# A 32-batch decoder kernel: the opening block dissolved into the main loop, the last layer's factors composed among the steps of the first batches

**Trace summary.** How to read it: one execution, slowest core, us unless ns; L and a number is a source line. 1 busy time by engine, 2 the same in 40 slices (tenths; PEclk the granted TensorE clock), 3 DMA queues, 4 the chain that set the end, 5 groups by cost and what they waited for, 6 DMA issues and landing times.

```text
span 2546.2 us, 95561 instructions
## 1 busy us (share of the span) xinstructions
PE 2268.8 (89%) x40576; PEld 1851.9 (73%) x40576; DVE 1962.0 (77%) x6185; ACT 1450.1 (57%) x5093; POOL 373.3 (15%) x516
## 2 busy tenths in 40 slices
PE   6589999999999999999999999999999999999875
PEld 4467777777777777777777777777777777777763
DVE  3258888878888887788888878888888788888753
ACT  0346565656656565565656566656565665656531
POOL 0001111111111111111111111111111111111111
PEclk9589999999999999999999999999999999999986
DMA  6000000000000000000000000000000000000000
GB/s 271 2 6 8 9 9 8 9 5 8 8 9 9 8 9 5 8 8 9 9 9 9 8 4 8 9 9 9 8 9 5 8 8 9 9 8 8 3 6 3
DMA packets 29529, 35.73 MB, mean 14 GB/s; under 512 B 3240, under 2 KB 27824, under 8 KB 28464
## 3 DMA queue, kind: packets, MB, share of 16 engines
q1 hardware_dynamic: 29104, 29.62, 3.4%
HBM read 27.51 MB, written 2.10 MB: 12 GB/s over the span
## 4 chain that ended last, share of the span: by engine, by line
PE 50%; DVE 28%; ACT 15%; issue 4%; POOL 0%; POOLq 0%; DVEq 0%; ACTq 0%
PE ps L525 28%; PE ps L528 8%; ACT probs L1079 5%; PE ps L785 3%; DVE probsT L1322 3%; PE ps L869 3%; ACT probs L1064 3%; PE ps L917 2%; ACT ey L1004 2%; DVE x_rows L1186 2%; DVE small L1227 2%; PE ps L802 2%; DVE qk_v L1310 1%; DVE probs L1454 1%; DVE p L1229 1%
## 5 line engine op out<-in xcount | busy, mean ns | idle before, releaser
L1112 POOL TENSOR_TENSOR small<-small,weights 128x1 f32<-128x1 f32 x256 | 149.6, 584 | 1188.9 <-DVE small L1175 1188.9
L1027 ACT ACTIVATE probs<-ps,small 128x128 f32<-128x128 f32 x1024 | 286.1, 384 | 30.6 <-DVE small L1315 29.0
L1322 DVE COPY probsT<-ps 128x512 f32<-128x512 f32 x384 | 262.9, 685 | 34.9 <-PE ps L528 31.3
L528 PE MATMUL ps<-weights,probs 128*128 128x128 f32 x1536 | 256.1, 291 | 33.9 <-ACT probs L1027 16.2
L1315 DVE TENSOR_REDUCE small<-ps 128x4 f32<-128x512 f32 x384 | 254.0, 683 | 16.4 <-PE ps L869 8.8
L528 PEld LDWEIGHTS ps<-weights,probs 128*128 128x128 f32 x1536 | 179.5, 146 | 86.3 <-ACT probs L1027 44.7
L1123 POOL TENSOR_TENSOR probs<-probs,small 128x256 f32<-128x256 f32 x128 | 108.9, 851 | 875.9 <-DVE small L1451 875.9
L948 ACT COPY x_T<-ps 128x128 f32<-128x128 f32 x128 | 34.1, 267 | 300.9 <-PE ps L528 300.9
L1079 ACT ACTIVATE probs<-ps,small 128x128 f32<-128x128 f32 x512 | 181.6, 375 | 18.6 <-DVE small L1315 17.1
L525 PE MATMUL ps<-wz,ss 64*64 64x72 f32 x6144 | 158.2, 230 | 35.8 <-DVE wz L1269 35.6
L525 PEld LDWEIGHTS ps<-wz,ss 64*64 64x64 f32 x6144 | 131.1, 138 | 67.7 <-DVE wz L1269 49.1
(11 more groups left out here) (200 smaller groups left out, 5385.4 us busy)
## 6 DMA issues: line engine op xcount, KB each, us to landing
weights<-in_wpack SPq DMA_DIRECT2D x1, 5703.5 KB
fc_B<-in_b SPq DMA_DIRECT2D x2, 2048.0 KB, 13.4
fc_A<-in_a SPq DMA_DIRECT2D x2, 2048.0 KB, 23.1
x_in_rows<-in_x SPq DMA_DIRECT2D x32, 64.0 KB, 1.8
x_in_T<-in_xT SPq DMA_DIRECT2D x32, 64.0 KB, 1.8
ctx_T<-in_ctxT SPq DMA_DIRECT2D x32, 64.0 KB, 1.9
ctx_rows<-in_ctx SPq DMA_DIRECT2D x32, 64.0 KB, 1.9
mask_i<-in_mask SPq DMA_DIRECT2D x32, 64.0 KB, 2.0
```

The lines of the kernel that those rows point to most:

```text
L528: return nc.tensor.transpose(dst, src, ident)
L1027: ins = nc.scalar.activation(probs(s, g)[:, j], bank(s, SCORE_BANK[g], 128 * j, 128), ACT.Exp, bias=sm(s, "nb", 4 * g + j, 1), scale=-1.0)
L1112: nc.gpsimd.tensor_tensor(sm(s, out), sm(s, ve), w("mhalf"), ALU.pow).then_inc(sem(done, s), 1)
L1322: V.tensor_copy(probsT(s, n % 4).rearrange("p a b -> p (a b)"), bank(s, 2)).then_inc(sem("pT", s), 1)
```

**Old kernel.**

| what | before |
| --- | --- |
| time, median of 3 runs (lowest to highest) | 2554.89 us (2550.74 to 2559.74) |
| the profiled execution: time / span | 2548.0 us / 2546.2 us |
| granted TensorE clock, mean over the span | 0.948 |
| busy share of the span: TensorE / VectorE / ScalarE / GpSimd | 89% / 77% / 57% / 15% |
| chain that ended last: TensorE / VectorE / ScalarE | 50% / 28% / 15% |
| DMA moved | 35.73 MB, of which 17.24 MB in the first 60 us |

**Computes.**

```python
def _L1_ffn_ref(x, fc1_A, fc1_B, fc2_A, fc2_B, fc1_logits, fc2_logits):
    def _compose_weight(logits, A, B):   # A: (32, d_in, 64), B: (32, 64, d_out)
        vals, idx = jax.lax.top_k(logits, 32)
        w = jax.nn.softmax(vals / 1.0)
        return jnp.einsum('k,kir,kro->io', w, A[idx], B[idx])
    W1 = _compose_weight(fc1_logits, fc1_A, fc1_B)   # (128, 512)
    W2 = _compose_weight(fc2_logits, fc2_A, fc2_B)   # (512, 128)
    h = jax.nn.gelu(jnp.einsum('bsd,df->bsf', x, W1))
    return jnp.einsum('bsf,fd->bsd', h, W2)

x = _layernorm(x + _L0_attn_ref(x, ...))       # landmark (Nystrom) attention, 6 Newton steps
x = _layernorm(x + _L0_xattn_ref(x, ctx, ...))
x = _layernorm(x + _L0_ffn_ref(x, ...))        # top-1 of 8 experts
x = _layernorm(x + _L1_attn_ref(x, ...))
x = _layernorm(x + _L1_xattn_ref(x, ctx, ctx, mask, ...))
x = _layernorm(x + _L1_ffn_ref(x, ...))
```

**Change tried.** The opening block and its barrier are removed. The packed weights are reordered so that those of the landmark attention's start come first, and a load of these alone (849 columns, 0.43 MB) is issued right after batch 0's transposed input; the rest follows in three pieces, behind the first pair of factors. What the block did becomes a fourth stream of steps, `START`, with places among those of the first batches: 16 matmuls `f1.*` among the Newton steps of batch 0, 16 groups of 4 matmuls `f2.*` later. The two pairs of factors use the same buffers one after the other (5.2 MB, under lane 1's buffers), so the second pair is loaded after the first is composed, and lane 1's first use waits for the second composition. The scaling by the mix and the preparation of constants move from VectorE to GpSimd. The factor on the landmark attention's query weights is applied by ScalarE as the query leaves PSUM, once for every batch, instead of to the weights. The diff, cut to its core:

```diff
+    ("n_q", D), ("n_k", D), ("n_v", D), ("n_p", D), ("ident", 128), ("ones2", 128), ("ident2", M),
+    ("mask16", H), ("mhalf", 1),
...
+NW_FIRST = WCOL["mhalf"][0] + 1
...
+START = {
+    "sp": (
+        "load -1000.0000  factors 62.1304  "
+    ),
+    "pe": (
+        "f1.0 24.4354  f1.1 25.1258  f1.2 26.2722  f1.3 26.6386  f1.4 26.6400  f1.5 27.5664  f1.6 28.3508  "
+        "f1.7 30.1062  f1.8 35.1936  f1.9 36.2230  f1.10 38.3154  f1.11 40.8118  f1.12 46.0872  "
+        "f1.13 50.6546  f1.14 57.2710  f1.15 62.1294  f2.0 81.0288  f2.1 87.1288  f2.2 93.8804  "
+        "f2.3 98.8888  f2.4 101.0908  f2.5 102.8018  f2.6 109.2494  f2.7 111.0104  f2.8 114.8224  "
+        "f2.9 120.3384  f2.10 125.1028  f2.11 128.5934  f2.12 136.5768  f2.13 137.5838  f2.14 140.4564  "
+        "f2.15 143.7884  "
+    ),
+    "act": (
+        "mix -1000.0000  "
+    ),
+    "pool": (
+        "scale0 36.0000  prepare 40.0000  scale1 60.0000  "
+    ),
+    "dve": (
+        "clear -1000.0000  mix -999.0000  col -998.0000  f1 63.6294  f2 145.7884  "
+    ),
+}
...
-        with ExitStack() as pre:
-            A1 = sb("fc1_A", [128, 16, D], scope=pre)
-            B1 = sb("fc1_B", [128, 16, FF], scope=pre)
-            A2 = sb("fc2_A", [128, 16, FF], scope=pre)
-            B2 = sb("fc2_B", [128, 16, D], scope=pre)
...
-            @block.sync
-            def _(sp):
-                sp.dma_start(R[:], rows.to_broadcast([128, NR])).then_inc(rows_in, 16)
-                for n, (dst, src) in enumerate(((A1, a1), (B1, b1), (B2, b2w), (A2, a2))):
-                    for half in range(2):
-                        c = slice(8 * half, 8 * half + 8)
-                        sp.dma_start(dst[:, c], src[:, c]).then_inc(fc_in[n], 16)
-                sp.dma_start(xin[:], x[0]).then_inc(weights_in, 16)
-                sp.dma_start(xTin[:], xT[0]).then_inc(weights_in, 16)
-                sp.dma_start(W[:], wpack).then_inc(weights_in, 16)
-                sp.wait_ge(padded, 1)
-                sp.dma_start(b2s[0:EXPERTS], b2).then_inc(weights_in, 16)
-                sp.wait_ge(weights_in, 16 * 4)
-            @block.scalar
-            def _(act):
-                act.wait_ge(mix_max, 1)
-                for n in range(2):
-                    nc.scalar.activation(lw[:, n], row(f"l{n + 1}"), ACT.Exp, bias=tmp[:, 2 + n:3 + n],
-                                         accum_out=tmp[:, 4 + n:5 + n]).then_inc(mixed, 1)
...
-                for n, a in ((0, A1), (1, B2)):
-                    dve.wait_ge(fc_in[2 * n], 32)
-                    nc.vector.tensor_tensor(a[:], a[:], over(lcol[:, n], D), ALU.mult).then_inc(scaled, 1)
-                dve.wait_ge(weights_in, 16 * 4)
-                for g in range(TG):
-                    link(nc.vector.tensor_tensor(kaug[:, g], w("kpat"), w("kpos"), ALU.mult))
-                    link(nc.vector.tensor_scalar(kaug[:, g], kaug[:, g], w("x_rel", g, 1), None, ALU.mult))
-                for name, scale in (("n_q", SC8), ("x_q4", SC8), ("c_q", SC8), ("y_q", SC64), ("y_bq", SC64)):
-                    nc.vector.tensor_scalar(w(name), w(name), -scale, None, ALU.mult)
-                nc.vector.tensor_copy(ident_bf[:], ident)
-                nc.vector.tensor_scalar(dropped[0:EXPERTS], W[0:EXPERTS, WCOL["ident"][0]:WCOL["ident"][0] + EXPERTS].unsqueeze(2)
-                                        .to_broadcast([EXPERTS, EXPERTS, 128]), -1e30, None, ALU.mult)
-                nc.vector.tensor_copy(causal_bf[:], w("causal"))
-                dve.wait_ge(composed, 2)
-                nc.vector.tensor_copy(F1[:], PS[0][:, 0])
-                nc.vector.tensor_copy(F2[:], PS[0][:, 1].rearrange("p (f n) -> p f n", f=4))
-                dve.drain()
-            @block.tensor
-            def _(pe):
-                pe.wait_ge(scaled, 1)
-                pe.wait_ge(fc_in[1], 32)
-                for c in range(16):
-                    mm = nc.tensor.matmul(PS[0][:, 0], A1[:, c], B1[:, c], start=(c == 0), stop=(c == 15))
-                mm.then_inc(composed, 1)
-                pe.wait_ge(scaled, 2)
-                pe.wait_ge(fc_in[3], 32)
-                for f in range(4):
-                    for c in range(16):
-                        mm = nc.tensor.matmul(PS[0][:, 1, 128 * f:128 * f + 128],
-                                              A2[:, c, 128 * f:128 * f + 128], B2[:, c],
-                                              start=(c == 0), stop=(c == 15))
-                mm.then_inc(composed, 1)
-        nc.clear_and_free_semaphores(pre_sems)
-        nc.all_engine_barrier()
...
+        of_lane = [lane_buffers(0)]
+        with ExitStack() as factors:
+            fa = sb("fc_A", [128, 8192], scope=factors)
+            fb = sb("fc_B", [128, 2048], scope=factors)
+        of_lane.append(lane_buffers(1))
+        xs, xTs, x1, x1T, cs, cTs, ms, madd, qk, ka, k8, pp, pT, xbo, cn, xn, cnT, xnT = zip(*of_lane)
...
+    mixed = [(fb[:].rearrange("p (c d) -> p c d", c=16), a1, fa[:].rearrange("p (c f) -> p c f", c=16), b1),
+             (fb[:].rearrange("p (c d) -> p c d", c=16), b2w, fa[:].rearrange("p (c f) -> p c f", c=16), a2)]
...
+        if start is not None:
+            order += [(place, -1, 0, k, name) for k, (name, place) in enumerate(steps(START[engine]))]
...
+        def start():
+            sp.dma_start(xTin[:], xT[0]).then_inc(once("first_in"), 16)
+            sp.dma_start(W[:, 0:NW_FIRST], wpack[:, 0:NW_FIRST]).then_inc(once("first_in"), 16)
+            for n in range(2):
+                sp.dma_start(mix[:, n], rows[:, RCOL[f"l{n + 1}"][0]:RCOL[f"l{n + 1}"][0] + PRIM].to_broadcast([128, PRIM])
+                             ).then_inc(once("mix_in"), 16)
+            sp.dma_start(xin[:], x[0]).then_inc(once("first_in"), 16)
+            factor_loads(0)
+            third = (NW - NW_FIRST) // 3
+            for n in range(3):
+                c = slice(NW_FIRST + third * n, NW if n == 2 else NW_FIRST + third * (n + 1))
+                sp.dma_start(W[:, c], wpack[:, c]).then_inc(once("weights_in"), 16)
+            sp.dma_start(R[:], rows.to_broadcast([128, NR])).then_inc(once("weights_in"), 16)
+            sp.wait_ge(once("padded"), 1)
+            sp.dma_start(b2s[0:EXPERTS], b2).then_inc(once("weights_in"), 16)
+            yield "load"
+            sp.wait_ge(once("composed"), 1)
+            factor_loads(1)
+            yield "factors"
+        def factor_loads(n):
+            small, small_src, big, big_src = mixed[n]
+            sp.dma_start(small, small_src).then_inc(once("small_in"), 16)
+            for half in range(2):
+                c = slice(8 * half, 8 * half + 8)
+                sp.dma_start(big[:, c], big_src[:, c]).then_inc(once("factor_in"), 16)
         def rest(s):
+            if s.number == 1:
+                sp.wait_ge(once("composed"), 2)
             if s.turn:
                 sp.wait_ge(sem("proj", s), last_use("proj", s, 3))
             sp.dma_start(cTs[s][:], ctxT[s.number]).then_inc(sem("ctxT_in", s), 16)
@@ -512,7 +464,7 @@
             sp.dma_start(out[s.number], xs[s][:]).then_inc(stored[s], 16)
             yield "rf.ln"
 
-        run("sp", nystrom, rest)
+        run("sp", nystrom, rest, start)
...
+            else:
+                pe.wait_ge(once("first_in"), 16 * 3)
...
+                if s.number == 0:
+                    pe.wait_ge(once("weights_in"), 16 * 5)
+                    pe.wait_ge(once("prepared"), 1)
+                if s.number == 1:
+                    pe.wait_ge(once("ffn_w"), 2)
...
+            if s.number == 0:
+                pe.wait_ge(once("ffn_w"), 2)
...
-        run("pe", nystrom, rest)
+        def start():
+            small, _, big, _ = mixed[0]
+            pe.wait_ge(once("scaled"), 1)
+            pe.wait_ge(once("factor_in"), 16 * 2)
+            for c in range(16):
+                mm = mmul(PS[1][:, 0], small[:, c], big[:, c], start=(c == 0), stop=(c == 15))
+                if c == 15:
+                    mm.then_inc(once("composed"), 1)
+                yield f"f1.{c}"
+            pe.wait_ge(once("scaled"), 2)
+            pe.wait_ge(once("factor_in"), 16 * 4)
+            for f in range(4):
+                for c in range(16):
+                    mm = mmul(PS[1][:, 1, 128 * f:128 * f + 128], big[:, c, 128 * f:128 * f + 128], small[:, c],
+                              start=(c == 0), stop=(c == 15))
+                    if c % 4 == 3:
+                        if f == 3 and c == 15:
+                            mm.then_inc(once("composed"), 1)
+                        yield f"f2.{4 * f + c // 4}"
+        run("pe", nystrom, rest, start)
...
-            copy(q1[:], bank(s, 0, 0, 128)).then_inc(sem("n_qk", s), 1)
+            nc.scalar.mul(q1[:], bank(s, 0, 0, 128), -SC8).then_inc(sem("n_qk", s), 1)
...
+            if s.number == 1:
+                act.wait_ge(once("composed"), 2)
...
+        def start():
+            act.wait_ge(once("mix_max"), 1)
+            for n in range(2):
```

(116 more changed lines are left out.)

**After the run.** Change in run time: -1.3%.

| | before | after |
| --- | --- | --- |
| time, median of 4 runs each | 2552.89 us | 2521.65 us |
| ratio, 95% interval | | 0.987 [0.9836, 0.9904] |
| the profiled execution: time / span | 2548.0 / 2546.2 us | 2522.18 / 2520.2 us |
| granted TensorE clock, mean | 0.948 | 0.953 |
| DMA moved | 35.73 MB | 35.75 MB |

The kernel got 31.2 us faster by the medians. One of the four runs after was disturbed (2784.44 us at a mean granted clock of 0.739) and is left out of the ratio, though not of the median; the other three alone have a median of 2521.13 us.

What follows compares the result with a forecast made beforehand. TensorE was taken to set the steady-state pace, with the change acting only on the first 200 us. The sum was 2554.9 - 46.8 + 14 = 2522 us, predicted between 2505 and 2540 us.

Steps and rivals of the forecast that it cites:

- 14 us in the ramp: Batches 0 and 1: inserted compositions give back 8 us and 5 us, plus 1 us for stalls.
- The beginning: Start of the kernel: the loop begins at about 6 us instead of 52.77, removing 46.8 us.
- The first composition over batch 0: f1 matmuls in batch 0: most fit behind Newton steps; the first eight, where gaps are few, are charged 8 us.
- a fuller TensorE may raise it, so I add nothing: Ramp: granted clock of 0.55 and 0.80 doubles some inserted work, but fuller TensorE may raise it; 0 us added.
- The second composition over batch 1: Second factors' sixteen pieces of 0.9 us beside lane 0: a third is charged, 5 us.
- Stalls: Ramp: factor reload, GpSimd scaling and lane 1's waits taken as hidden, with 1 us for stalls.
- The reload of the factors: Between the two compositions: the reload of 5 MB is taken as hidden.
- The rival of the prediction: Ramp: all inserted matmuls in the chain at half clock, 63 us, giving 2571 us; slower by over 0.3%: chance 0.02.

**Why the prediction was right, and where its terms were off.**

The prediction took off 46.8 us for a loop that begins at about 6 us, gave back 14 us in the ramp and arrived at 2522 us; measured were 2521.65 us, 31.2 us less than before (ratio 0.987 [0.9836, 0.9904]). It started from 2554.9 us, the median of three runs, so the gain it foresaw was 32.8 us; with a fourth run the median before is 2552.89 us. The main cause is the one it named: the loop begins at 8.34 us instead of 52.77, because loads and compositions no longer stand ahead of it, and the ramp gives back 13.6 of these 44.4 us. That this is all of the gain was shown by putting the same steps ahead of the loop again, with everything else of the change kept: the kernel then took 2563.87 us, 1.0055 [1.0017, 1.0092] of the time before.

That the sum held so closely was luck: the misses of its terms, of up to 9 us, cancelled.

- **The beginning: 44.4 us removed, not 46.8.** I took the 5.97 us at which the row weights were usable as the time of the first loads. The first projection waits on one semaphore for three loads, and the last of them, the rows of x, was issued fifth and arrived only at 8.3 us. The projection doesn't read them, and the weights that it reads were in at about 4.7 us; what splitting the semaphore would give back wasn't tried.
- **The first composition over batch 0: about nothing, not 8 us.** The stretch in which the first seven matmuls stand grew by 4.1 us, as assumed in kind: there the chain has few gaps. (Another 0.7 us went ahead of them, where VectorE worked on the mix's columns before batch 0's query landmark; the prediction has no term for it.) The other nine, behind the matmul groups of the Newton steps, made those steps faster: 25.6 us from the first step to the sixth instead of 30.7. The step that failed is "a fuller TensorE may raise it, so I add nothing", said of the clock: it was worth 5 us. Before the change TensorE waits up to 1.9 us between Newton groups of 1.24 us and is granted 0.50 of its clock; with a 1.1 us matmul in nine of the ten gaps it is granted 1.00 and a group takes 0.73 us. With seven of these nine matmuls taken out the same stretch took 29.7 us at a granted clock of 0.58, and batch 2 began no earlier (162.6 against 163.0 us). The Trainium skill, "TensorE: Matmul & The Clock Gate", section "What's actually happening", says that a gate lets only part of the clock's pulses through and that it follows how busy the engine has been. The trace agrees, with these two levels.
- **The second composition over batch 1: 11.4 us, not 5.** I read 14.2 us of idle time in 126 to 200 us as room for two thirds of 14.5 us of work. There was almost none: in batch 1's stretch (first projection to that of batch 2) TensorE became busy for 12.6 us more and lost only 1.2 us of idle time. The matmuls stand at fixed points of the order, and the longest waits of the chain were mostly left standing: those for VectorE's `ey` were 2.1 us before and 2.4 after, those for ScalarE's `e` 1.4 and 1.8; one, for `k_landmarks`, fell from 1.9 to 0.2 us. With only 4 of the 64 matmuls the stretch was 69.9 us instead of 80.5, and the kernel took 2509.09 us. The size is that of one trace: in two other kernels that kept all 64 matmuls (one without the seven of the first composition, one with a short scaling) the stretch was 78.9 and 78.4 us, 9.9 and 9.3 us over that of before.
- **Stalls: 2.4 us, not 1.** The reload of the factors is hidden, as assumed. The scaling moved to GpSimd is not: its one instruction of 3.61 us held a VectorE step of batch 0's last Newton iteration for 3.11 us instead of 0.19. With the scaling cut to 128 of 2048 columns TensorE's wait for that step fell from 4.47 to 1.54 us, and the 2.4 us were gone (13.9 us from the sixth Newton step to batch 1's first projection, 14.0 before the change, 16.5 after).

In the form of the prediction: 44.43 - 0.74 - 4.09 + 5.07 - 2.43 - 11.42 = 30.82 us by the two traces at batch 2, beside 31.2 us by the medians. The rival of the prediction, all inserted matmuls in the chain at half clock for 63 us and 2571 us in all, didn't come true on either count: the inserted matmuls were busy for 39.1 us, and behind the Newton groups they added nothing to the chain, as they kept the clock at full there.

**What to carry to other kernels.**

A block ahead of a pipelined loop was worth its length here, 44.4 us, less the 13.6 us that its work cost inside the ramp; price the latter by the places, not by the engine's idle share. In a stretch where one chain alone keeps TensorE half idle, inserted matmuls can come free or better, because they raise the clock of the steps around them; in a stretch with two chains they cost most of their time here, 9.3 to 11.4 us for matmuls that took 14.5 us ahead of the loop. Before work is moved to an idle engine, look for what it runs beside.

**What the runs showed of the hardware.**

- Less work on TensorE made the same chain slower, 29.7 against 25.6 us. With matmul groups of 1.24 us and waits of up to 1.9 us between them the granted clock stayed at 0.50 (1.2 GHz) for 30.7 us; with a matmul of 1.1 us in nine of ten of these waits it was 1.00 (2.4 GHz).
- A VectorE instruction with two operands in SBUF (`wz<-ey,ss`, 32 elements per partition) that came 0.54 us after a GpSimd multiplication of 3.61 us ended only with it, after 3.11 us. VectorE instructions that read one operand from PSUM (`p<-ps,small`) beside GpSimd's first scaling (13.81 to 17.41 us) kept their 0.29 us. The loop shows the same in the kernel before: VectorE's addition `k<-k`, both operands in SBUF, took 1.07 us beside a GpSimd multiplication of 1.55 us and ended with it, where the same addition for the query took 0.23 us. The Trainium skill, "SBUF — State Buffer", section "Who interferes with whom", says: "A DVE instruction with two SBUF inputs contends with a GpSimd instruction that reads SBUF". The trace agrees, with 3.11 us for 0.19.
- The same loop behind the ramp differed by up to 12 us between single executions of six kernels (2061.8 to 2074.0 us), more than the 4.1 us of the Newton steps and the 2.4 us of the scaling; these could be read only in their own stages.
